# Values of two attentions projected in one pass, sums shuffled in PSUM, and other step lists, in a fused transformer layer pair

**Profiler page.** How to read it: one execution, slowest core, us unless ns; L and a number is a source line. 1 busy time by engine, 2 the same in 40 slices (tenths; PEclk the granted TensorE clock), 3 DMA queues, 4 the chain that set the end, 5 groups by cost and what they waited for, 6 DMA issues and landing times.

```text
span 970.1 us, 27661 instructions
## 1 busy us (share of the span) xinstructions
PE 899.9 (93%) x11726; PEld 743.0 (77%) x11726; DVE 678.8 (70%) x1042; ACT 654.5 (67%) x1454; POOL 384.1 (40%) x507
## 2 busy tenths in 40 slices
PE   5889979999999999999999999999999999989893
PEld 4677767887878888787788778887788877778683
DVE  6463783869658793869748694878849696585755
ACT  4585655757858676777857677577758686577662
POOL 3253145163524335254443435244451534244332
PEclk9899989999999999999999999999999999999997
DMA  9200001000010000200020000200010000010000
GB/s 246 80 27 1 1 8 36 2 24 2 13 56 2 13 3 12 56 13 2 13 55 2 13 2 13 56 1 13 2 55 2 16 2 2 1 32 2 12 1 23
DMA packets 30755, 22.20 MB, mean 23 GB/s; under 512 B 14503, under 2 KB 29866, under 8 KB 30634
## 3 DMA queue, kind: packets, MB, share of 16 engines
q1 hardware_dynamic: 27952, 20.43, 7.4%
q10 hardware_dynamic: 2682, 0.01, 0.2%
HBM read 16.24 MB, written 4.19 MB: 21 GB/s over the span
## 4 chain that ended last, share of the span: by engine, by line
PE 77%; ACT 9%; DVE 8%; issue 4%; POOL 2%; DMA 1%; DVEq 0%; POOLq 0%; ACTq 0%
PE ring L943 25%; PE ring L1107 11%; PE ring L1045 9%; PE ring L1090 8%; PE ring L1009 6%; PE scores L1034 6%; PE ring L934 3%; PE ring L1076 3%; PE ring L1066 3%; PE ring L1080 2%; ACT kbd0S L591 1%; DVE mx L853 1%; DVE su L854 1%; DVE cT L875 1%; DVE su L844 1%
## 5 line engine op out<-in xcount | busy, mean ns | idle before, releaser
L853 DVE TENSOR_REDUCE mx<-su 128x16 f32<-128x1024 f32 x128 | 154.9, 1210 | 26.7 <-POOL su L725 26.1
L854 DVE TENSOR_TENSOR su<-su,mx 128x1024 f32<-128x1024 f32 x128 | 168.3, 1315 | 4.4
L611 ACT ACTIVATE su<-ring 128x512 f32<-128x512 f32 x256 | 137.2, 601 | 49.8 <-PE ring L1045 49.1
L1045 PE MATMUL ring<-ident,su 128*128 128x128 f32 x1024 | 137.1, 281 | 19.2 <-DVE su L854 9.7
L1045 PEld LDWEIGHTS ring<-ident,su 128*128 128x128 f32 x1024 | 118.0, 144 | 38.8 <-DVE su L854 22.6
L725 POOL TENSOR_TENSOR su<-su,off_c 128x1024 f32<-128x1024 f32 x32 | 77.2, 2429 | 134.5 <-DVE su L844 134.5
L725 POOL TENSOR_TENSOR su<-su,off_s 128x1024 f32<-128x1024 f32 x32 | 75.5, 2366 | 128.8 <-DVE su L844 128.6
L943 PE MATMUL ring<-zT,w 128*128 128x256 f32 (+1 forms) x576 | 117.9, 359 | 1.5 <-ACT zT L572 1.1
L1107 PE MATMUL ring<-w,su 128*128 128x256 f32 x512 | 118.6, 382 | 0.0
L943 PEld LDWEIGHTS ring<-zT,w 128*128 128x128 f32 x576 | 99.1, 190 | 16.1 <-ACT zT L572 2.8
L1107 PEld LDWEIGHTS ring<-w,su 128*128 128x128 f32 x512 | 95.0, 190 | 13.7 <-issue 1.0
(11 more groups left out here) (158 smaller groups left out, 1721.7 us busy)
## 6 DMA issues: line engine op xcount, KB each, us to landing
xin<-in_x SPq DMA_DIRECT2D x16, 256.0 KB, 2.8
ein<-in_ctx SPq DMA_DIRECT2D x16, 256.0 KB, 3.3
out<-res SPq DMA_DIRECT2D x14, 256.0 KB, 3.3
w<-in_L_xattn_w SPq DMA_DIRECT2D x2, 1024.0 KB, 6.5
mask_c<-in_mask_Bx1xSxS_ff SPq DMA_DIRECT2D x16, 64.0 KB, 2.0
mask_g<-in_mask_Bx1xSxS_ff SPq DMA_DIRECT2D x16, 64.0 KB, 2.8
w_qkv<-in_L_xattn_w_qkv SPq DMA_DIRECT2D x1, 768.0 KB, 5.6
w_kv<-in_L_xattn_w_kv SPq DMA_DIRECT2D x1, 512.0 KB, 7.6
```

What stands on the lines that cost most here:

```text
L611: nc.scalar.activation(su[s][:, SLOT[step[2:]], n * 512:(n + 1) * 512], bank(step, tile, f"p{n}")[:], ACT.Exp).then_inc(by_act[s].sem, 1)
L853: link(dve.tensor_reduce(top, v, AX.X, ALU.max))
L854: dve.tensor_tensor(v, v, top.unsqueeze(2).to_broadcast([P, 16, SEQ]), ALU.subtract).then_inc(shifted[s].sem, 1)
L1045: last = nc.tensor.transpose(b[:, c * P:(c + 1) * P], su[s][:, SLOT[step[2:]], lo:lo + P], ident[:])
```

**Old kernel.**

- time, median of 3 executions: 972.62 us (972.3 to 973.75)
- profiled execution, its own time and its span: 972.0 us, 970.1 us
- PE busy (TensorE matmul): 899.9 us, 93%
- PEld busy (weight load): 743.0 us, 77%
- DVE busy (VectorE): 678.8 us, 70%
- ACT busy (ScalarE): 654.5 us, 67%
- POOL busy (GpSimd): 384.1 us, 40%
- the chain that ended last: PE 77%, ACT 9%, DVE 8%, issue 4%
- VectorE, 200 to 800 us: one shuffle, PSUM to SBUF: 449 ns
- VectorE, 200 to 800 us: copy_predicated into PSUM: 428 ns
- VectorE, 200 to 800 us: copy_predicated into SBUF, of SBUF: 740 ns

**Computes.**

```python
# layer 0: 16 heads of 16
ln = layernorm(x, ln1_s, ln1_b)
q, k, v = split(ln @ w_qkv + b_qkv)                  # 256 x 768
x = x + merge(attention(q, k, v, ltor_mask)) @ w_ao + b_ao          # "S"
q = layernorm(x, ln2_s, ln2_b) @ w_q + b_q
k, v = split(ctx @ w_kv + b_kv)                      # 256 x 512
x = x + merge(attention(q, k, v, cross_mask)) @ w_co + b_co         # "C"
x = x + gelu(layernorm(x, ln3_s, ln3_b) @ w1 + b1) @ w2 + b2        # hidden 1024
# attention: scores * mask - 10000 * (1 - mask), softmax, times v
# layer 1: 32 query heads of 8 in groups of 4 on 8 key heads
q = x @ Wq + bq
k, v = ctx @ Wk + bk, ctx @ Wv + bv                  # 256 x 64 each
p = softmax(q k^T / sqrt(8) + mask)
x = x + (p v) @ Wo + bo                                             # "G"
out = layernorm(x) * gamma + beta
```

**Modification.**

`W` takes the place of the value steps of `C` and `G`: for one half of a tile two matmuls of 320 columns (256 of `C`, 64 of `G`), whose weights lie side by side in `w_kv`, and ScalarE then spreads both from one bank. `SW` first writes the contexts of odd heads, then shuffles the other sums in place in PSUM, and writes the sums to `rec` last; the buffer `odd_sums` is gone. The step `BO` stands ahead of the first `PO` and no longer ahead of the first `PT` on TensorE, and ahead of the first `PO` on VectorE; the masked key columns of `C` and `G` are made after the first and second `MX`. Three column loads go out on SyncE's queue, and TensorE does 24 transposes of the identity into the last ring bank before its first step. All lists of steps are others. The word lists of ScalarE, GpSimd and SyncE and part of the rest are left out.

```diff
--- before.py
+++ after.py
@@ -56,98 +56,98 @@
 
 
 PE_ORDERS = ("""
-LN01a KP0Sa QP0Sa LN01b V0Sa SC0S0a LN11a ET1 V0Sb ET0 KP1Sa QP0Sb KP0Sb KP1C SC0S0b PT0S00 KP0C V1G PO0S0 V0C
-PT0S10 OP0Sa V1Sa PO0S1 V1C LN02a OP0Sb QP0Ca SC0C0a QP1Sa LN02b LN11b V0G QP0Cb QP1Sb KP1G SC0C0b KP1Sb KP0G
-SC1S0a PT0C00 ET1 ET0 SC1S0b PO0C0 V1Sb PT0C10 PO0C1 V0C PT1S00 OP0Ca OP0Cb PT1S10 PO1S0 PO1S1 LN03b OP1Sa LN03a
-OP1Sb H01 H00 H03 H02 Y00 Y01 Y02 Y03 LN12a XT0 QP0G LN12b LN01 SC0G0 QP1Ca V0S SC1C0a QP1Cb PT0G01 SC0G1 KP0S
-KP0C KP0G PT0G00 QP0S SC1C0b PT1C00 PO0G0 SC0S0 PO1C0 PT0G10 OP1Ca PT0G11 PT1C10 PO0G1 PO1C1 V0G LN13a OP1Cb V1C
-PT0S00 OP0G PT0S10 PO0S0 ET0 LN13b PO0S1 H11 OP0S H10 H13 Y10 LN02 H12 QP0C Y11 SC0C0 Y12 Y13 XT1 QP1G PT0C10
-SC1G0 PT0C00 LN11 PO0C1 PO0C0 SC1G1 KP1S OP0C PT1G01 QP1S PT1G00 KP1G LN03 SC1S0 PO1G0 H03 H01 H00 H02 PT1G11
-V1S PT1G10 Y00 Y01 PO1G1
+LN01a KP0Sa QP0Sa LN01b V0Sa SC0S0a LN11a KP0Sb ET0 QP0Sb ET1 KP1Sa LN11b SC0S0b V0Sb PT0S00 V1Sb PO0S0 KP0G W01
+OP0Sa PT0S10 KP0C LN02a PO0S1 KP1Sb W00 QP0Ca OP0Sb SC0C0a QP1Sa ET0 LN02b W11 QP0Cb V1Sa SC0C0b QP1Sb SC1S0a
+PT0C00 W10 PO0C0 SC1S0b KP1G KP1C ET1 OP0Ca PT0C10 PT1S00 PO0C1 PO1S0 PT1S10 OP0Cb PO1S1 OP1Sa LN03a LN03b OP1Sb
+H02 H00 H01 Y00 H03 Y01 Y02 Y03 LN12a LN12b XT0 QP0G LN01 SC0G0 KP0C QP1Cb QP1Ca SC0G1 QP0S PT0G01 KP0G SC1C0a
+PT0G00 KP0S PT0G11 PO0G0 SC1C0b W00 PT0G10 SC0S0 V0S PT1C00 PO0G1 PO1C0 W01 PT1C10 ET0 OP1Ca PO1C1 OP0G PT0S00
+OP1Cb PT0S10 PO0S0 PO0S1 LN13a LN13b H11 OP0S H10 H12 Y10 LN02 Y11 QP0C H13 SC0C0 Y12 Y13 XT1 QP1G PT0C10 SC1G0
+PT0C00 LN11 PO0C1 PO0C0 KP1S V1S OP0C PT1G01 SC1G1 PT1G00 QP1S KP1G LN03 PO1G0 SC1S0 PT1G11 W10 H00 H01 H03 H02
+PT1G10 Y00 Y01 PO1G1 Y02 Y03 W11 XT0 OP1G QP0G
 """, """
-Y02 Y03 OP1G XT0 PT1S10 QP0G PT1S00 SC0G0 PO1S1 PO1S0 KP0C OP1S LN01 SC0G1 PT0G00 KP1C LN12 QP0S QP1C PT0G01
-SC1C0 PT0G10 PT0G11 PO0G0 PO0G1 KP0S V0S SC0S0 PT1C10 OP0G PT1C00 PO1C1 PO1C0 V1G KP0G V0C ET1 OP1C PT0S00
-PT0S10 PO0S0 PO0S1 V1C LN13 OP0S H12 H10 H11 H13 LN02 Y10 QP0C Y11 SC0C0 Y12 Y13 V0G XT1 ET0 QP1G PT0C00 SC1G0
-PT0C10 LN11 PO0C0 PO0C1 SC1G1 V1S OP0C PT1G00 PT1G01 QP1S KP1S LN03 PO1G0 H03 PT1G11 SC1S0 H02 H01 H00 PT1G10
-KP1G Y00 Y01 PO1G1
+PT1S10 PT1S00 SC0G0 PO1S1 PO1S0 KP0C OP1S LN01 SC0G1 PT0G00 KP1C LN12 QP0S QP1C PT0G01 SC1C0 PT0G11 PT0G10 PO0G0
+PO0G1 KP0S W00 V0S SC0S0 PT1C00 OP0G PT1C10 PO1C0 PO1C1 W01 KP0G PT0S00 OP1C PT0S10 PO0S0 PO0S1 ET1 LN13 OP0S
+H11 H12 H10 H13 LN02 Y10 QP0C Y11 SC0C0 Y12 Y13 XT1 ET0 QP1G PT0C00 SC1G0 PT0C10 LN11 PO0C0 PO0C1 SC1G1 V1S OP0C
+PT1G00 PT1G01 QP1S KP1S LN03 PO1G0 W10 SC1S0 PT1G11 H01 H02 H00 H03 PT1G10 Y00 Y01 PO1G1 KP1G Y02 Y03 W11 XT0
+OP1G QP0G
 """)
...
 DVE_ORDERS = ("""
...
 """, """
-SW1G0 PO1G0 MX1G10 SC1S10 ST01 SC1S00 MX1S10 MX1S00 SW1G1 PO1G1 Y0 OP1G ST14 SC0G01 SC0G00 PO1S1 PO1S0 MX0G00
-OP1S ST12 SC0G11 SC0G10 MX0G01 MX0G10 MX0G11 SC1C10 SC1C00 SW0G0 SW0G1 MX1C10 PO0G0 PO0G1 MX1C00 SC0S00 OP0G
-SC0S10 PO1C1 PO1C0 MX0S00 MX0S10 OP1C ST13 ST04 PO0S0 PO0S1 OP0S ST02 ST11 SC0C00 SC0C10 Y1 MX0C00 MX0C10 SC1G00
-SC1G01 MX1G00 PO0C1 PO0C0 MX1G01 OP0C ST03 SC1G10 SC1G11 MX1G11
+MX1S00 ST01 SW1G1 PO1G1 Y0 MX1S10 OP1G ST14 SC0G00 SC0G01 PO1S1 PO1S0 MX0G00 OP1S ST12 SC0G10 SC0G11 MX0G01
+MX0G11 MX0G10 SC1C00 SC1C10 SW0G0 SW0G1 PO0G0 MX1C00 PO0G1 MX1C10 SC0S00 SC0S10 OP0G PO1C0 MX0S00 PO1C1 MX0S10
+OP1C ST13 ST04 PO0S1 PO0S0 OP0S ST02 ST11 SC0C00 SC0C10 Y1 MX0C00 MX0C10 SC1G00 SC1G01 MX1G00 PO0C1 PO0C0 MX1G01
+OP0C ST03 SC1G11 SC1G10 MX1G11 SW1G0 PO1G0 SC1S00 MX1G10 SC1S10
...
@@ -194,7 +194,7 @@
         return [("turn", "act")]
     if kind in ("QP", "KP"):
         return [("proj", "act")]
-    if kind == "V":
+    if kind in ("V", "W"):
         return [("v", "act")]
     if kind == "PT":
         return [("p0", "act"), ("p1", "act")]
@@ -227,17 +227,17 @@
 
 def build(nc, io, out):
     turns = io["x"].shape[0] * SEQ // (NSTREAM * TOK)
-    PE = program(PE_ORDERS, turns, SC="RB", PT="BO")
+    PE = program(PE_ORDERS, turns, SC="RB", PO="BO")
     DVE = program(DVE_ORDERS, turns, SC="RB")
-    masks = DVE.index((("RB", 0), 0)) + 1
-    DVE.insert(next(n for n in range(masks, len(DVE)) if DVE[n][0][0] != "SC"), (("BO", 0), 0))
+    DVE.insert(next(n for n in range(len(DVE)) if DVE[n][0][0] == "PO"), (("BO", 0), 0))
     ACTS, POOL, SP = (program(order, turns) for order in (ACT_ORDERS, POOL_ORDERS, SP_ORDERS))
     HALVED = {(whole(step), tile) for steps in (PE, DVE, ACTS, POOL, SP) for step, tile in steps if step != whole(step)}
     JOBS = [(step, tile, job, taker) for step, tile in PE for job, taker in jobs_of(step)]
     BANK = {entry[:3]: n % RING for n, entry in enumerate(JOBS)}
     SCORES = [(step, tile) for step, tile in PE if step[0] == "SC"]
     FIRST = {"DVE RB": DVE.index(next(e for e in DVE if e[0][0] == "RB")),
-             "DVE BO": DVE.index(next(e for e in DVE if e[0][0] == "BO")),
+             "DVE C": [n for n in range(len(DVE)) if DVE[n][0][0] == "MX"][0] + 1,
+             "DVE G": [n for n in range(len(DVE)) if DVE[n][0][0] == "MX"][1] + 1,
              "POOL SC": POOL.index(next(e for e in POOL if e[0][0] == "SC"))}
 
     with ExitStack() as ctx:
@@ -253,7 +253,8 @@
         w_qkv = sb("w_qkv", KC, 3 * D)
         w_ao = sb("w_ao", KC, D)
         w_q = sb("w_q", KC, D)
-        w_kv = sb("w_kv", KC, 2 * D)
+
+        w_kv = sb("w_kv", KC, 2 * D + 64)
         w_co = sb("w_co", KC, D)
         w_1 = sb("w_1", KC, HID)
         w_2 = sb("w_2", HC, D)
@@ -261,11 +262,10 @@
 
         g_q = sb("g_q", KC, D)
         g_k = sb("g_k", KC, 2 * 64)
-        g_v = sb("g_v", KC, 64)
         g_o = sb("g_o", KC, D)
         w_of = {"S": (w_qkv[:, :, 0:D], w_qkv[:, :, D:2 * D], w_qkv[:, :, 2 * D:3 * D], w_ao),
                 "C": (w_q, w_kv[:, :, 0:D], w_kv[:, :, D:2 * D], w_co),
-                "G": (g_q, g_k, g_v, g_o)}
+                "G": (g_q, g_k, None, g_o)}
         col_ln = {n: (sb(f"ln{n}_s", KC), sb(f"ln{n}_b", KC)) for n in (1, 2, 3)}
         col_q = {a: sb(f"bias_q_{a}", KC) for a in "SCG"}
         col_k = {a: sb(f"bias_k_{a}", KCHUNKS[a]) for a in "SCG"}
@@ -317,7 +317,6 @@
         vb = [{a: sb(f"vb{s}{a}", NB, VWIDTH[a]) for a in "SCG"} for s in both]
         ones_of = sb("ones", 32)
         rec = [sb(f"rec{s}", SUB, D) for s in both]
-        odd_sums = [sb(f"odd_sums{s}", D) for s in both]
         cT = [sb(f"cT{s}", KC, TOK) for s in both]
         res = [sb(f"res{s}", SUB, D) for s in both]
         su = [sb(f"su{s}", SLOTS, UNIT) for s in both]
@@ -377,7 +376,8 @@
         finished = made("result_ready", POOL, "FN")
         reciprocal = made("reciprocal_ready", ACTS, "PO")
         act_link = made("act_to_itself", ACTS, "PO")
-        dve_link = made("dve_to_itself", DVE, "ST", "MX", "SW")
+        dve_link = [Signal(sem(f"dve_to_itself{s}"), [(*e, n) for e in DVE if e[0][0] in ("ST", "MX", "SW") and e[0][1] == s
+                                                      for n in range(2 if e[0][0] == "SW" else 1)]) for s in both]
         swapped = made("grouped_sums_in_place", DVE, "SW")
         chosen = made("grouped_contexts_in_place", DVE, "SW")
         pool_link = [Signal(sem(f"pool_to_itself{s}"), [(*e, n) for e in POOL if e[0][0] in ("ST", "FN") and e[0][1] == s
@@ -452,8 +452,11 @@
             load(ein, e_v, e_loaded, 0, 0)
             weight("w_ao", w_ao[:], io["w_ao"])
             load(ein, e_v, e_loaded, 1, 0)
+            column("cols_C", col_q["C"], io["b_q"])
+            column("cols_C", col_k["C"], io["b_kv"][0:D])
+            column("cols_M", col_1, io["b1"])
             weight("w_co", w_co[:], io["w_co"])
-            weight("w_kv", w_kv[:], io["w_kv"])
+            weight("w_kv", w_kv[:, :, 0:2 * D], io["w_kv"])
             for k in range(KC):
                 for j in range(2):
                     sp.dma_start(g_o[64 * j:64 * j + 64, k, :],
@@ -463,7 +466,7 @@
                 spread(f"rows_{a}", row_o[a], io[name])
             for r in range(2):
                 weight("g_k", g_k[:, :, 64 * r:64 * r + 64], io["Wk"])
-            weight("g_v", g_v[:], io["Wv"])
+            weight("g_v", w_kv[:, :, 2 * D:2 * D + 64], io["Wv"])
             weight("w_q", w_q[:], io["w_q"])
             load(mask_c, mc_v, mc_loaded, 0, 0)
             load(mask_c, mc_v, mc_loaded, 1, 0)
@@ -521,16 +524,13 @@
             column("cols_S", col_k["S"], io["b_qkv"][D:2 * D])
             column("cols_1", col_ln[1][0], io["ln1_s"])
             column("cols_1", col_ln[1][1], io["ln1_b"])
+
+            act.wait_ge(s_const, 1)
+            nc.scalar.preload_act_table_set("natural_log_exp_and_others")
+            nc.scalar.activation(first_exp[:], ones1[:, 0:1], ACT.Exp)
             for tile, src in ((row_v["S"], io["b_qkv"][2 * D:3 * D]), (row_v["C"], io["b_kv"][D:2 * D]),
                               (row_vn, io["bv"]), (row_kn, io["bk"]), (row_qn, io["bq"])):
                 row("rows", tile, src)
-            column("cols_C", col_q["C"], io["b_q"])
-            column("cols_C", col_k["C"], io["b_kv"][0:D])
```

(98 more changed lines are left out.)

49 lines of the change are left out of this document (17 added, 32 removed).

**Forecast.** The prediction took TensorE to bound the kernel, with 77% of the chain of waits. It summed 972.6 - 9.0 + 1 - 2 - 2 = 960.6, so 960 us, with 951 to 969 us in 8 of 10 cases.

**After the run.** Slower: a run takes 0.67% more time than it did.

The changed kernel takes 978.11 us (median of 14 executions, 974.8 to 981.87) against 972.49 us for the kernel before (14 executions, 968.23 to 973.75). The ratio is 1.0067, with an interval of 1.005 to 1.0084: it is slower by two thirds of a per cent. The profiled execution after took 981.7 us, among the longest of the fourteen, and has a span of 979.6 us.

What follows compares the result with a forecast made beforehand.

Steps and rivals of the forecast that it cites:

- Matmul work taken off: Value projections on TensorE: 128 matmuls of 320 columns, estimated 313 ns each, 40.0 us in place of 49.0, 9.0 us off.
- What leaves TensorE's stream shortens the run nearly one for one.: TensorE from 200 to 800 us, holding 77% of the chain of waits: work removed there shortens the run nearly equally.
- The lists, counted as 2 us won: The other lists of steps were to win 2 us, above all in the last 71 us.
- ScalarE's extra copies and the later sums, counted as 1 us: 128 more ScalarE copies, some 20 us, and sums about 0.43 us later 32 times on VectorE: nearly all hidden, 1 us lost.
- The start, counted as 2 us: Bias step, 2.80 us, no longer ahead of the first score transposes, fills their wait for VectorE instead: 2 us won.
- The strongest way to the other side: Late values or sums ahead of a TensorE context lose about 1 us in each of 14 turns: 978 us; slower 0.07.

**Why the prediction was wrong.**

The forecast was 960 us with 951 to 969, and the kernel took 978.1 us, 0.67% slower than before.

**The main cause.** The joint pass, with the lists of steps that it asks for, costs more than all else in the change gains, because it takes separate value steps, which filled waits of TensorE, out of the places where they did so. With everything of the change but the joint pass and the lists, the kernel took 962.7 us (ratio to before 0.9929, 0.9902 to 0.9955); with them 978.1 us (1.0067, 1.005 to 1.0084), so the two together cost 1.4%, about 13 us. With the joint pass alone added to the 962.7 us kernel, its steps as near to the old places as their reads and writes allow, it took 982.7 us (1.0146). It shows as idle time of TensorE, the engine that sets the pace: from 2.1 us in a turn with the values apart to 5.5 us in those lists, and 4.4 us in the changed kernel, where before had 2.4. In five turns at full clock the changed kernel's TensorE worked 4.5 us less than before and stood still 10.4 us more. The cross values of stream 1 (1.99 us of TensorE) had stood ahead of the transposes of a layer norm, and the grouped values of stream 0 (1.00 us) ahead of the transposes of the MLP's result; in the changed kernel TensorE waits there 1.35 and 0.85 us in a turn, and 0.83 us ahead of stream 0's first transposes of scores, where 0.3 to 0.5 us of it is a subtraction of VectorE that lasts longer while GpSimd works. A joint step must stand where both of its results may be written, which for stream 1 is behind the grouped contexts of the tile before and ahead of the next cross contexts. That the lost time lies in these waits is seen in the traces; that each is there for want of a filler is argued, and one filler put back did not mend the time.

Not all of the 13 us need be waits. Five turns at full clock take 5.8 us more than with the values apart; the rest lies mostly in the start and behind the turns, 5.1 and 6.9 us in the profiled executions, and there the clock differs too, with about 17 and 28 us at half clock in place of 7 and 15. What that can do, two kernels with the same list of TensorE steps show, the values apart, copied whole or by halves: 6 us more at half clock behind the turns, and 3.1 us more time. How much of the clock's share the lists bring about is open.

**Matmul work taken off.** The forecast said 9.0 us, by 313 ns for a matmul of 320 columns. Measured, 128 of them are busy 41.3 us, 323 ns each, against 49.0 us before: 7.7 us. Against the same lists with the two matmuls apart (46.9 us) it is 5.6 us. The size was right within a fifth.

**"What leaves TensorE's stream shortens the run nearly one for one."** This is the step that failed. All 9.0 us were counted as won, with no term for the waits that open where a value step had stood. With the places held, the rule is about half true: the joint matmul took 5.6 us of work off and shortened the kernel by 2.6 us by its medians, 4 us by the ratios to before (1.0108 and 1.0067, whose intervals touch). With the places changed it failed altogether: in the five turns 4.5 us less work came with 5.9 us more time. Even with the joint pass in stream 0 alone, in the places of before, the kernel took 969.3 us where it had taken 962.7 with the values apart (965.4 with the values apart and copied by halves), and its turn 111.2 us in place of 111.0. TensorE was busy 97.4% of the time in the turns, and that share tells that the engine seldom stands still, not that each piece of its work sets the end: a piece that is cut can come back as a wait for an engine whose result isn't there yet. The chain of waits after says it too, with VectorE at 16% of it in place of 8%, and TensorE at 68% in place of 77%.

**The lists, counted as 2 us won.** They could not be counted from any row, and a list of steps isn't neutral to a change that binds steps together. In the turns and behind them the profiled execution of the changed kernel lost 5.9 and 3.9 us. The new lists are no mere mishap: put into the lists of before, the joint pass took 982.7 us, with a turn of 115.1 us among them. Nor does one filler heal it: with stream 1's cross values put back ahead of the layer norm's transposes, the wait there went and waits of 0.8 us for ScalarE's key copies and of 0.6 us ahead of scores came in its place, the idle time of a turn stayed at 4.4 us, and the kernel took 990.5 us.

**ScalarE's extra copies and the later sums, counted as 1 us.** Right that they are hidden. Copies by halves, with all else apart in the lists of before, left the turn at 111.0 us (965.4 us in all). The old order of the sums in the changed kernel gave 980.1 us, and a turn of 112.7 us in place of 112.5: the shuffle in PSUM costs nothing that these runs can show.

**The start, counted as 2 us.** The forecast had the bias step fill a wait for VectorE that would be there anyway. A gain was right, its size too small and its reason half right, and then the lists hid it. Before, VectorE's part of the bias step, which waited 6.1 us for TensorE's, stood ahead of the first row maximum, and TensorE, once through its 2.80 us of that step, waited 4.1 us for the first shifted scores: the bias step did not fill a wait, it made one. With the bias step ahead of the first contexts, the loads moved and the lists of before, the first grouped scores come at 96.1 us in place of 101.5, 5.4 us earlier (3.3 us in the kernel with copies by halves, which had more half clock there), and the wait of 4.1 us is gone; which of these side parts gives how much wasn't tried apart. In the changed kernel they come at 101.2 us. ScalarE's key and value copies (`kbd0G`, `vb0G`) hold TensorE up around 42 us there, which is part of it (without the warm-up transposes these waits are as long, and the scores come at 99.2 us):

```profile
42.41 0.66 PE L1073 MATMUL ring<-ident,su 128*128 128x128 f32 x4 [2.30 <-ACT kbd0G L591]
...
44.22 2.05 PE L961 MATMUL ring<-eT,w_kv 128*128 128x256 f32 x4 [1.15 <-ACT vb0G L617]
```

**The strongest way to the other side** was put at 978 us, with 1 us lost in each turn by values that arrive late. The time is the one measured, the loss in the turns is there and the start gained nothing, as it said, but the mechanism is another, so that the number is met in part by luck: the waits are not ahead of contexts for values, they are ahead of transposes for VectorE and ScalarE, where a filler is gone. It deserved far more than 7%.

**What stays open:** how much of the 13 us lies in the new lists as they are and how much in the joint pass under the best lists that there could be. Both lists that were tried with it lose, and the new lists with all values apart were not tried. The 3.9 us behind the turns were located but not traced to one step, and up to some 3 us of them, by estimate from half of 7 us more at half clock, can be the clock. Of the joint pass in stream 0 alone the profiled execution took 967.3 us; the 2 us to its median of 969.3 are not explained.
